# Layer-0 attention of a two-layer transformer kernel: stacked queries and keys of heads 2 to 15 go through memory and come back by transposing transfers; four output banks

### What is the reference?

```python
q, k = feature_map(q, gamma, beta), feature_map(k, gamma, beta)   # layer norm over the 16 columns
q = q * D ** (-0.5)
attn = jnp.einsum('bqhd,bkhd->bhqk', q, k) ** 2
attn = jnp.where(mask, attn, 0.0)
o = jnp.einsum('bhqk,bkhd->bqhd', attn, v)
z = jnp.sum(attn, axis=-1)
o = o / (jnp.swapaxes(z, 1, 2)[..., None] + EPS)
```

### What does the change do?

For heads 2 to 15 the stacks are not made by TensorE and VectorE. Instead the sync engine stores SLT to a tensor in device memory, two token tiles at a time as they become ready, and loads each head's queries and keys from there by transfers that transpose, straight into STK, once the scores of the head two before are done. Heads 0 and 1 keep the old way. The two PSUM banks of the stacks are then free after head 1's, and the outputs of the four query groups have a bank each (4 to 7) in place of two in turn. The expert weights are loaded in four parts between the transfers of heads 3 to 6. The loops are unrolled for one more head in front, and some small loads share other semaphores.

```diff
+        STACKS = nc.dram_tensor("l0_stacks", [2, T, H0, P], BF16)
...
+        PE_STACKS = 2
...
             pe.wait_ge(sem("l0_vr"), h + 1)
-            if not (isinstance(h, int) and h == 0 and g < 2):
-                pe.wait_ge(sem("l0_oev"), 4 * h + g - 1)
+            past(pe, "l0_oev", 4 * (h - 1) + g + 1)
...
-                    last = nc.tensor.matmul(PS[0:D0 + 1, OPS + g % 2, skip:256], VR[:, p, sb, :], AT[g][:, cols],
+                    last = nc.tensor.matmul(PS[0:D0 + 1, OPS + g, skip:256], VR[:, p, sb, :], AT[g][:, cols],
...
         def pe_head(pe, h, p, first=False, final=False):
-            pe.wait_ge(sem("l0_stke"), 2 * h + 2)
+            if isinstance(h, int) and h < PE_STACKS:
+                pe.wait_ge(sem("l0_stke"), 2 * h + 2)
+            else:
+                pe.wait_ge(sem("l0_st1" if p else "l0_st0"), 16 * (h - p))
...
-            if not final:
+            if first:
                 l0_stack(pe, h + 1, 0)
...
-            if not final:
+            if first:
                 l0_stack(pe, h + 1, 1)
...
         def dve_head(dve, h, r, first=False, final=False):
...
-            if not final:
+            if first:
                 dve_stack_out(dve, h + 1, 1 - r % 2, 0)
...
-            if not final:
+            if first:
                 dve_stack_out(dve, h + 1, 1 - r % 2, 1)
...
-            sp.wait_ge(sem("l0_slots"), 4)
-            load("up", UP[:], up)
-            load("down", DOWN[:], down)
+            stacks = STACKS.ap().rearrange("k (n p) h c -> k p n h c", p=P)
+            for g in range(NT // 2):
+                for qk, done in enumerate(("l0_qslots", "l0_slots")):
+                    sp.wait_ge(sem(done), g + 1)
+                    for tt in (2 * g, 2 * g + 1):
+                        sp.dma_start(stacks[qk][:, tt], SLT[:, qk, tt].rearrange("p h s d -> p h (s d)"))\
+                            .then_inc(sem("l0_s2"), 16)
+            sp.wait_ge(sem("l0_s2"), 16 * 2 * NT)
+            for h in range(2, H0):
+                sp.wait_ge(sem("l0_score"), 10 * (h - 1))
+                for qk in range(2):
+                    sp.dma_start(STK[:, h % 2, qk, :], STACKS.ap()[qk][:, h, :], transpose=True)\
+                        .then_inc(sem("l0_st1" if h % 2 else "l0_st0"), 16)
+                if 3 <= h < 7:
+                    e = slice(5 * (h - 3), 5 * (h - 3) + 5)
+                    load("moe", UP[:, e], up[:, e])
+                    load("moe", DOWN[:, e], down[:, e])
...
-            pool.wait_ge(sem("ld_up"), 16)
-            pool.wait_ge(sem("ld_down"), 16)
+            pool.wait_ge(sem("ld_moe"), 16 * 2 * 4)
```

More of the change, by code:

```diff
@@ L256, in build, with past @@
         OPS, SPB = 4, (6, 7)
+        PE_STACKS = 2
         LN_BANKS = (0, 1)
+        def past(eng, name, value):
+            if not (isinstance(value, int) and value <= 0):
+                eng.wait_ge(sem(name), value)
         def l0_scores(pe, h, p, g, loads):
@@ L300, in l0_av @@
                 if g < 2:
-                    last = nc.tensor.matmul(PS[0:D0 + 1, OPS + g % 2, skip:256], VR[:, p, sb, :], AT[g][:, cols],
+                    last = nc.tensor.matmul(PS[0:D0 + 1, OPS + g, skip:256], VR[:, p, sb, :], AT[g][:, cols],
                                             start=first, stop=final)
                 else:
-                    o = PS[0:32 + D0 + 1, OPS + g % 2, skip:256]
+                    o = PS[0:32 + D0 + 1, OPS + g, skip:256]
                     nc.tensor.matmul(o, VRS[:, p, sb, :], AHI[g][:, cols], start=first, stop=False)
@@ L402, in dve_stack_out @@
             dve.wait_ge(sem("l0_stk"), 2 * h + qk + 1)
-            if not (isinstance(h, int) and h < 2):
-                dve.wait_ge(sem("l0_score"), 10 * (h - 1))
             nc.vector.tensor_copy(STK[:, p, qk, :].rearrange("p (b t) -> p b t", b=2), PS[:, SPB[0]:SPB[1] + 1, :])\
@@ L421, in dve_out @@
             done = sem("l0_oev" if g < 2 else "l0_oh")
-            nc.vector.tensor_copy(out_rows(h, r, g), PS[0:D0 + 1, OPS + g % 2, 0:256]).then_inc(done, 1)
+            nc.vector.tensor_copy(out_rows(h, r, g), PS[0:D0 + 1, OPS + g, 0:256]).then_inc(done, 1)
         def dve_out_add(dve, h, r, g):
             dve.wait_ge(sem("l0_oh"), 2 * h + g - 1)
-            nc.vector.tensor_tensor(out_rows(h, r, g), PS[32:32 + D0 + 1, OPS + g % 2, 0:256], out_rows(h, r, g),
+            nc.vector.tensor_tensor(out_rows(h, r, g), PS[32:32 + D0 + 1, OPS + g, 0:256], out_rows(h, r, g),
                                     ALU.add).then_inc(sem("l0_oev"), 1)
@@ L456, in loop_heads4 @@
             one(0, 0, first=True)
+            one(1, 1)
             with eng.Fori(0, (H0 - 4) // 4) as i:
-                for r in (1, 2, 3):
+                for r in (2, 3):
                     one(4 * i + r, r)
-                one(4 * i + 4, 0)
-            one(H0 - 3, 1)
+                for r in (0, 1):
+                    one(4 * i + 4 + r, r)
             one(H0 - 2, 2)
@@ L780, in build @@
         READY = (3, 4, 7, 8)
-        def past(eng, name, value):
-            if not (isinstance(value, int) and value <= 0):
-                eng.wait_ge(sem(name), value)
         def pair_at(i):
@@ L1359, in _ @@
             load("cst", CST[:], consts)
+            load("cst", WRR[:], wr.rearrange("(c p) n -> p c n", p=P))
             load("late", WO0[:], wo0.rearrange("(c p) n -> p c n", p=P))
-            load("wr", WRR[:], wr.rearrange("(c p) n -> p c n", p=P))
             load("late", GSUS[:], gsus)
@@ L1376, in _ @@
             load("wrn", WKR[:], wkr.rearrange("p h d -> p (h d)"))
-            load("wd", WDR[:], wd.rearrange("(c p) n -> p c n", p=P))
+            load("wrn", WDR[:], wd.rearrange("(c p) n -> p c n", p=P))
             def one(h, p):
@@ L1499, in _ @@
             ln_act(act, 0, LN_BANKS, (2, 3))
-            act.wait_ge(sem("ld_wr"), 16)
+            act.wait_ge(sem("ld_cst"), 32)
             nc.scalar.copy(WRH[:], WRR[:]).then_inc(sem("wr_hi"), 1)
@@ L1553, in _ @@
                 moe_act(act, 2 * i + 1, 1)
-            act.wait_ge(sem("ld_wd"), 16)
+            act.wait_ge(sem("ld_wrn"), 48)
             nc.scalar.copy(WDH[:], WDR[:]).then_inc(sem("wd_hi"), 1)
             l1_products_out(act)
-            act.wait_ge(sem("ld_wrn"), 32)
+            act.wait_ge(sem("ld_wrn"), 48)
             l1_latents_act(act)
@@ L1609, in _ @@
             dve.wait_ge(sem("ld_wq"), 16)
-            dve.wait_ge(sem("ld_cst"), 16)
+            dve.wait_ge(sem("ld_cst"), 32)
             nc.vector.tensor_tensor(wc, WQR[:, :, 0:2 * D].rearrange("p c (n d) -> p c n d", d=D0),
@@ L1722, in _ @@
                 ln_dve_lo(dve, 2, LN2_BANKS, j)
-            dve.wait_ge(sem("ld_wrn"), 32)
+            dve.wait_ge(sem("ld_wrn"), 48)
             l1_latents_dve(dve)
```

### What did one profiled run look like?

The page is one execution under the profiler, slowest core; times in us unless marked ns, Lnnn a source line. Parts: engine busy times, 40 slices in busy tenths (PEclk is TensorE's granted clock), DMA queues, the critical chain, the costliest instruction groups (busy, mean ns, idle before and its releaser), DMA issues.

```text
span 833.3 us, 16763 instructions
## 1 busy us (share of the span) xinstructions
PE 743.7 (89%) x5080; PEld 622.0 (75%) x5080; DVE 623.9 (75%) x1078; ACT 549.0 (66%) x1114; POOL 437.5 (53%) x469
## 2 busy tenths in 40 slices
PE   2927888889878999999989689999999999999898
PEld 1615666666666799989768568888888888889687
DVE  5497999999966987876469857777777777766663
ACT  4445888888716566653616778888888888873450
POOL 5163565656514333422248756677767776745320
PEclk9966999999999999999999989999999999999999
DMA  4006000000009600000000000000000000013001
GB/s 138 1 0 253 1 2 0 0 0 1 1 2 251 166 0 0 0 0 2 0 1 1 0 2 27 14 13 13 25 13 13 25 13 13 13 27 114 1 1 51
DMA packets 9001, 24.96 MB, mean 30 GB/s; under 512 B 3392, under 2 KB 6208, under 8 KB 8256
## 3 DMA queue, kind: packets, MB, share of 16 engines
q1 hardware_dynamic: 8960, 24.45, 9.4%
HBM read 23.33 MB, written 1.11 MB: 29 GB/s over the span
## 4 chain that ended last, share of the span: by engine, by line
PE 71%; DVE 14%; ACT 6%; issue 6%; POOL 2%; DMA 1%; DVEq 0%; ACTq 0%; SPq 0%; POOLq 0%
PE PS L152 9%; PE PS L842 8%; PE PS L153 8%; PE PS L154 8%; PE PS L822 5%; PE PS L859 4%; PE PS L817 4%; PE PS L858 4%; PE PS L818 4%; PE PS L301 3%; DVE AL L378 2%; PE PS L305 2%; PE PS L306 2%; PE PS L564 2%; PE PS L267 1%
## 5 line engine op out<-in xcount | busy, mean ns | idle before, releaser
L1048 DVE TENSOR_TENSOR PTL<-PS,PTH 128x512 fp32r<-128x512 f32 (+1 forms) x160 | 101.3, 636 | 52.7 <-ACT PTH L971 52.2
L1036 DVE TENSOR_REDUCE NM<-PS 128x1 f32<-128x1024 f32 (+7 forms) x128 | 96.3, 753 | 25.5 <-PE PS L822 25.5
L971 ACT CAST PTH<-PS 128x512 fp32r<-128x512 f32 (+1 forms) x160 | 86.6, 543 | 30.8 <-PE PS L842 27.7
L964 ACT ACTIVATE PB<-PS,NM 128x1024 f32<-128x1024 f32 (+7 forms) x128 | 95.2, 745 | 10.3 <-DVE NM L1036 9.9
L353 ACT ACTIVATE AT<-PS 128x512 f32<-128x512 f32 (+1 forms) x160 | 86.4, 591 | 12.8 <-PE PS L267 12.7
L842 PE MATMUL PS<-IDF,PB 128*128 128x128 f32 x576 | 88.1, 276 | 1.3 <-DVE PTL L1048 1.2
L817 PE MATMUL PS<-KH,QH 128*128 128x512 f32 (+1 forms) x192 | 75.5, 393 | 7.9 <-DVE KL L1747 6.9
L858 PE MATMUL PS<-PTH,KVS 128*128 128x256 f32 x320 | 78.8, 282 | 0.0
L352 ACT ACTIVATE AH<-PS 128x512 fp32r<-128x512 f32 (+1 forms) x112 | 65.2, 582 | 16.7 <-PE PS L267 16.7
L822 PE MATMUL PS<-KH,QL 128*128 128x512 f32 (+1 forms) x192 | 76.1, 396 | 0.0
L859 PE MATMUL PS<-PTL,KVS 128*128 128x256 f32 x320 | 75.7, 281 | 0.0
(11 more groups left out here) (298 smaller groups left out, 2220.0 us busy)
## 6 DMA issues: line engine op xcount, KB each, us to landing
LB<-l_rows SPq DMA_DIRECT2D x16, 256.0 KB, 3.5
WO<-in_wo SPq DMA_DIRECT2D x1, 3072.0 KB, 29.5
UP<-in_up SPq DMA_DIRECT2D x1, 2560.0 KB, 8.9
DOWN<-in_down SPq DMA_DIRECT2D x1, 2560.0 KB, 14.6
WQN<-in_wqn SPq DMA_DIRECT2D x1, 1536.0 KB, 6.7
WV<-in_wv SPq DMA_DIRECT2D x1, 1536.0 KB, 14.8
GU<-in_gu SPq DMA_DIRECT2D x1, 1536.0 KB, 6.7
X<-in_x SPq DMA_DIRECT2D x2, 512.0 KB, 4.0
```

The costliest lines, as they stand in the source:

```text
L964: nc.scalar.activation(p_view(i), s_view(i), ACT.Exp, bias=stat(NM, p, i), accum_out=stat(LS, p, i))\
L971: nc.scalar.copy(PTH[:, n % 5, 0:w], PS[:, PT_BANKS[n % 2], 0:w]).then_inc(sem("a_ph"), 1)
L1036: nc.vector.tensor_reduce(stat(NM, p, i), s_view(i), axis=AX.X, op=ALU.max, negate=True).then_inc(sem("a_m"), 1)
L1048: nc.vector.tensor_tensor(PTL[:, slot, 0:w], PS[:, PT_BANKS[n % 2], 0:w], f(PTH[:, slot, 0:w]), ALU.subtract)\
```

### How fast was the old version?

| | |
|---|---|
| median of 3 runs | 836.44 us (835.07 to 836.81) |
| the profiled execution's own time | 834.99 us |
| its span in the trace | 833.3 us |
| mean granted TensorE clock | 0.973 |
| first and last score product of this stage (start) | 69.6 us, 225.6 us |
| busy share of the span: TensorE, VectorE, ScalarE, GpSimd | 89%, 75%, 66%, 53% |

### What did the forecast say?

VectorE was taken to bound the heads, then ScalarE: 8.3 us plus about half a microsecond of waits makes 8.85 us against 10.0, so 1.15 us over fourteen heads gives 16 us. Likeliest 820 us, range 808 to 846.

### What happened to the run time?

New time over old: 0.9747, so faster.

| | before | after |
|---|---|---|
| median | 836.11 us (835.07 to 836.81, 4 runs) | 814.74 us (814.32 to 815.60, 4 runs) |
| ratio | | 0.9747, 95% interval 0.973 to 0.9764 |
| the profiled execution's span | 833.3 us | 812.5 us |
| first and last score product (start) | 69.6 and 225.6 us | 69.1 and 205.0 us |
| from the last score product to the end of the span | 607.7 us | 607.5 us |

What follows compares the result with a forecast made beforehand.

Steps and rivals of the forecast that it cites:

- VectorE has almost no slack and sets the pace: In the sixteen heads, VectorE was taken as the limit: busy 38.35 us of 40, 9.6 us of each 10.0 us head.
- From TensorE go the sixteen identity products a head: In the heads, the change removes sixteen 128x128 products from TensorE; no time was given for this.
- The fourth output bank helps: In the heads, it was to help keep TensorE's order from giving the gain back; no separate size was given.
- A head goes from 10.0 to 8.85 us, because ScalarE needs 8.3 us and about half a microsecond of its waits survives: Each changed head was to gain 1.15 us; fourteen heads give 16 us.
- the half microsecond: ScalarE's waits for scores expected to survive in each head, about half a microsecond on top of 8.3 us busy.
- ScalarE becomes the busiest engine: In the heads after the change, ScalarE was to be busiest at 8.3 us a head, its squares taking 0.58 and 0.59 us.
- Two transposing transfers take no more than 7 us, inside the head they have: Each head's two 256 KB stack loads, 3.5 us each, were to take 7 us in a row, within one head.
- The row that the prediction went by: The profile's nearest transfer, 256 KB and taken as plain, landing in 3.5 us; used to size the transposing loads.
- The way to a slower kernel, pairs of 12 us: Slower transposing loads make heads from 3 on wait: thirteen lose 2 us each, about 862 us; slower by over 0.2% got 0.20.
- the 8.4 MB of stores: Stores to device memory: two of four groups ready well before the heads; the remaining 4.2 MB need about 15 us.
- the expert weights: Their loads, split over four heads, were claimed to be still needed much later; no time was given for them.
- 9.6 us of VectorE a head: VectorE's busy time in each head before the change; removing two casts, 2.44 us, was to leave 7.2 us.

### Why was the prediction right?

The prediction was 820 us, between 808 and 846; the kernel took 814.74 us where it took 836.11 before (ratio 0.9747, interval 0.973 to 0.9764). **The main cause: two casts of 1.22 us in each of heads 2 to 15 are gone from VectorE, which had set the pace.** With nothing but those casts put back on VectorE, and the outputs in two banks, the kernel took 837.64 us; with the two banks alone it took 816.33 us.

- *VectorE has almost no slack and sets the pace.* Right. It was busy 38.35 of 40 us within the heads, and 38.57 with the casts put back. Nothing waited for the casts that were put back, so the loss was VectorE's time.
- *From TensorE go the sixteen identity products a head.* The prediction gave them no term in the sum, and hardly any is due: putting them back on TensorE, with the outputs in two banks, made the heads 0.9 us longer in all, and the kernel 0.55 us, which is within the spread of its runs. The prediction did not say why TensorE would not be the next limit: it was busy 35.34 of 40 us, 8.8 us of a head of 10.0. With the products put back it was busy 39.79 of 40 us, so heads much shorter than the 8.6 us reached would hardly have been possible with them.
- *The fourth output bank helps.* It hardly does: with two banks again the sixteen heads took 136.1 us against 135.9.
- *A head goes from 10.0 to 8.85 us, because ScalarE needs 8.3 us and about half a microsecond of its waits survives.* The mechanism was right, and the half microsecond, an assumption that no row gave, is the term that was mis-sized. A head takes 8.6 us (93 squares in 80 us, ten to a head): ScalarE is busy 38.29 of 40 us, 8.2 us a head, and its waits are 3.1 us in 9.3 heads, 0.33 us each. So the gain was 1.4 us a head, 19.6 us in fourteen heads, where the forecast had 16; the traces show 20.1 us between the first and the last score product, and 0.7 us elsewhere.
- *ScalarE becomes the busiest engine.* Right, at 38.29 of 40 us, with TensorE close behind at 36.74. One more copy on ScalarE, 0.52 us until the next instruction starts, cost 0.26 us a head and 4.6 us in all. So ScalarE is near its limit, but it is not shown to set the pace alone: the chain of work that ended last, followed back from each instruction to what released it, runs 40% in ScalarE's instructions and 36% in TensorE's products. With both so close, 2.44 us of casts gave 1.4 us of a head and not more.
- *Two transposing transfers take no more than 7 us, inside the head they have.* Right, with room: each lands 3.4 us after its issue, a pair takes about 4.7 us, and the queue that issues them waited 75.2 us in 13 waits, 5.8 us each, for the scores before. The row that the prediction went by was not a plain load: it spreads one row of 4 KB over 64 partitions, so that its 3.5 us came so close was partly luck. The way to a slower kernel, pairs of 12 us, did not come to pass. Nor did the 8.4 MB of stores, which had landed by 72.2 us where the first transposing transfer was issued at 75.6, or the expert weights, loaded in four parts, make an engine wait in the heads.

One thing the prediction took for work was partly waiting. It counted 9.6 us of VectorE a head as busy; within them, the subtractions that make the remainders took 915 ns on average, and 666 ns after the change. Little of this waiting was won, for most of it moved: the subtraction of 136 columns, one a head, took 433 ns on average before and 1367 ns after. VectorE's busy time fell to 6.9 us a head (64.40 us in 9.3 heads), against the 7.2 us that the prediction left it. The next section but one shows such a wait.

### What carries over to other kernels?

Find the engine that is busy nearly all of the stage (here 96%) and take work off that one; what it is worth is the distance to the next engine's busy time a head, less the waits of that engine that survive (here 10.0 - 8.23 - 0.33 = 1.44 us), and not the duration of what was removed (2.44 us). A transposed operand that is known a head in advance can come through memory where the DMA is idle, as it was here; what has to be checked is that a pair of transfers lands within the time from the release of its buffer to its first use. Undoing one part at a time, with the result thrown away, told here which of several simultaneous edits did it.

### What did the runs show of the hardware?

A two-input VectorE instruction was held while a GpSimd instruction was under way, and the profile counted the time as VectorE's busy time. The timeline after the change, VectorE and then GpSimd (start, us, what):

```profile
119.67 0.69 DVE L387 TENSOR_TENSOR AL<-AT,AH 128x512 fp32r<-128x512 f32 x1
120.28 1.37 DVE L419 TENSOR_TENSOR VRS<-VA,VRS 128x136 fp32r<-128x136 f32 x1
...
124.57 0.69 DVE L387 TENSOR_TENSOR AL<-AT,AH 128x512 fp32r<-128x512 f32 x1
```

```profile
120.15 1.33 POOL L372 TENSOR_TENSOR AL<-AT,AH 128x512 fp32r<-128x512 f32 x1 [1.55 <-ACT AT L362]
...
122.83 1.08 POOL L378 TENSOR_SCALAR_AFFINE_SELECT AT<-AT 128x256 f32<-128x256 f32 x2
125.39 1.28 POOL L372 TENSOR_TENSOR AL<-AT,AH 128x512 fp32r<-128x512 f32 x1 [1.49 <-ACT AT L362]
```

The subtraction of 136 columns, which takes 0.29 us at its shortest in this trace, took 1.37 us and ended at 121.65, just behind GpSimd's end at 121.48; one of 512 columns, at 124.57 us, took 0.69 us while GpSimd was idle. Before the change the large subtractions were the ones that met GpSimd (one of 384 columns took 1.52 us, against 0.56 us at 118.63 us in the trace after, with GpSimd idle), which fits their mean of 915 ns. The Trainium skill, page "SBUF — State Buffer", section "SBUF: two separate sides", says that VectorE with two inputs in SBUF and a GpSimd instruction that reads SBUF hold a pair of ports by turns, for a whole instruction each. This trace agrees: VectorE's 0.29 us of work ended 0.17 us after GpSimd's 1.33 us.

Transposing on the way cost a 256 KB transfer nothing that shows in landing (3.4 us, against 3.4 us for one of that size in the same trace that does not transpose but spreads one row over 64 partitions). The Trainium skill, page "Advanced Engine Details and Errata", section "X-Bar Transpose (TRN2)", says that transposing transfers are as fast as regular ones; at this size the trace agrees, with that transfer as the nearest to compare. The issue took longer on the sync queue: 1.29 us (median) against 0.45 us for the other.

Before the heads, TensorE's products took differently long in kernels whose instructions up to there are the same or nearly so. Between 24 and 29 us it did 27 products in the changed kernel and 14 in the one with the casts put back, both at a recorded granted clock of 1.00, 2.4 GHz (products of 512 columns took 0.39 us and 0.63 us). The start of the heads goes with it: the kernels with 27 products in that stretch start them at 69.1 and 69.6 us, those with 15 or 16 between 71.3 and 71.7, and the one with 14, which did only 16 in the next 5 us too where the others did 26 or 27, at 73.5. What sets it stays open.
